# Graph attention layer: head products in 512 columns for high and low parts together, and the second attention's target logits by way of HBM

**Profiler page.** How to read it: one execution, slowest core, us unless ns; L and a number is a source line. 1 busy time by engine, 2 the same in 40 slices (tenths; PEclk the granted TensorE clock), 3 DMA queues, 4 the chain that set the end, 5 groups by cost and what they waited for, 6 DMA issues and landing times.

```text
span 2095.0 us, 43798 instructions
## 1 busy us (share of the span) xinstructions
PE 2058.5 (98%) x14895; PEld 1841.4 (88%) x14895; DVE 1414.6 (68%) x3097; ACT 952.1 (45%) x2223; POOL 785.2 (37%) x892
## 2 busy tenths in 40 slices
PE   5999999999999999999999999999999999999997
PEld 4888888888888888888888888888888889999997
DVE  4766666666666666666666666666666578888887
ACT  4544444444444444444444444444444445555554
POOL 3522222222222222222222222222222247777766
PEclk9999999999999999999999999999999999999999
DMA  7111111111111111111111111111110124344342
GB/s 288 28 38 38 37 37 37 36 36 38 40 39 38 39 36 36 36 36 36 36 36 36 36 36 36 36 36 36 36 36 27 68 81 146 124 134 137 121 147 93
DMA packets 109798, 126.56 MB, mean 60 GB/s; under 512 B 44864, under 2 KB 52928, under 8 KB 109760
## 3 DMA queue, kind: packets, MB, share of 16 engines
q1 hardware_dynamic: 109760, 126.06, 19.8%
HBM read 91.45 MB, written 34.57 MB: 60 GB/s over the span
## 4 chain that ended last, share of the span: by engine, by line
PE 96%; DVE 1%; POOL 1%; issue 1%; DMA 1%; ACT 0%; SPq 0%; POOLq 0%; DVEq 0%; ACTq 0%
PE h_ps L519 12%; PE t_ps L533 12%; PE h_ps L520 12%; PE h_ps L521 12%; PE t_ps L534 11%; PE t_ps L535 11%; PE h_ps L619 3%; PE h_ps L621 3%; PE h_ps L620 3%; PE t_ps L633 3%; PE t_ps L634 2%; PE t_ps L635 2%; PE x_ps L500 2%; PE t_ps L500 1%; PE h_ps L500 1%; PE x_ps L437 1%
## 5 line engine op out<-in xcount | busy, mean ns | idle before, releaser
L1288 POOL TENSOR_TENSOR h_lo<-h_full,h_hi 128x256 fp32r<-128x256 f32 x512 | 383.4, 749 | 1142.4 <-ACT h_hi L811 1137.6
L519 PE MATMUL h_ps<-g_hi,wh_hi 128*128 128x256 f32 x2048 | 590.6, 288 | 1.5 <-DVE g_lo L1025 0.8
L521 PE MATMUL h_ps<-g_hi,wh_lo 128*128 128x256 f32 x2048 | 578.3, 282 | 0.0
L520 PE MATMUL h_ps<-g_lo,wh_hi 128*128 128x256 f32 x2048 | 577.7, 282 | 0.0
L1100 DVE TENSOR_SCALAR h_full<-h_full 128x256 f32<-128x256 f32 x512 | 175.9, 344 | 459.5 <-ACT h_full L780 456.5
L780 ACT ACTIVATE h_full<-h_ps 128x256 f32<-128x256 f32 x512 | 196.0, 383 | 521.3 <-PE h_ps L521 518.5
L519 PEld LDWEIGHTS h_ps<-g_hi,wh_hi 128*128 128x128 f32 x2048 | 388.3, 190 | 39.7 <-DVE h_full L1102 1.2
L520 PEld LDWEIGHTS h_ps<-g_lo,wh_hi 128*128 128x128 f32 x2048 | 388.2, 190 | 29.5
L533 PE MATMUL t_ps<-wo_hi,h_hi 128*128 128x512 f32 x1024 | 412.1, 402 | 0.0
L534 PE MATMUL t_ps<-wo_lo,h_hi 128*128 128x512 f32 x1024 | 405.6, 396 | 0.0
L535 PE MATMUL t_ps<-wo_hi,h_lo 128*128 128x512 f32 x1024 | 398.9, 390 | 0.0
(11 more groups left out here) (169 smaller groups left out, 3335.3 us busy)
## 6 DMA issues: line engine op xcount, KB each, us to landing
mid<-o_buf SPq DMA_DIRECT2D x64, 256.0 KB, 2.0
o_in<-mid SPq DMA_DIRECT2D x32, 512.0 KB, 3.7
x_again<-in_x SPq DMA_DIRECT2D x32, 512.0 KB, 5.2
out<-res SPq DMA_DIRECT2D x64, 256.0 KB, 5.2
x_t_next<-in_x_t SPq DMA_DIRECT2D x62, 256.0 KB, 2.8
x_raw<-in_x SPq DMA_DIRECT2D x62, 256.0 KB, 2.9
attn<-f_mid SPq DMA_DIRECT2D x62, 128.0 KB, 4.2
wt_raw<-in_w_heads_t SPq DMA_DIRECT2D x4, 1024.0 KB, 9.2
```

The source lines that it names most:

```text
L519: mm(to, w_hi, g_hi[:, h, ft, :], start=ft == 0, stop=False)
L520: mm(to, w_hi, g_lo[:, h, ft, :], start=False, stop=False)
L521: last = mm(to, w_lo, g_hi[:, h, ft, :], start=False, stop=ft == FT - 1)
L1288: tt(h_lo[:, v % RING, :], h_full[:, v % RING, :], h_hi[:, v % RING, :].bitcast(F32), ALU.subtract)\
```

**Timings so far.**

| | before |
|---|---|
| median of 3 runs | 2095.03 us (2094.34 to 2095.79) |
| profiled execution | 2096.82 us, span 2095.0 us, mean granted clock 0.999 |
| busy PE / PEld | 2058.5 (98%) / 1841.4 (88%) |
| busy DVE / ACT / POOL | 1414.6 (68%) / 952.1 (45%) / 785.2 (37%) |
| busy tenths of DVE, 40 slices | 4766666666666666666666666666666578888887 |
| chain that ended last | PE 96%; DVE 1%; POOL 1%; issue 1%; DMA 1% |

**Computes.**

```python
def gat(x, adj, W, a):                      # x [B,N,F], W [H,F,O], a [H,2O]
    Wh = einsum('bnf,hfo->bhno', x, W)
    f1 = einsum('bhno,ho->bhn', Wh, a[:, :O])
    f2 = einsum('bhno,ho->bhn', Wh, a[:, O:])
    e = leaky(f1[:, :, :, None] + f2[:, :, None, :])
    attn = softmax(where(adj > 0, e, -1e9))
    return einsum('bhnm,bhmo->bhno', attn, Wh)

h = elu(gat(x, adj, W_heads, a_heads))      # four heads, joined to [B,N,2048]
out = elu(gat(h, adj, W_out, a_out))        # one head: the second attention
y = relu(out @ w1 + b1) @ w2 + b2 + out
result = layernorm(x + layernorm(y) * gamma + beta)
```

**Modification.** High and low parts of g become one tensor, and one matmul with 512 columns multiplies both with the high weights, into two halves of a PSUM bank; the low weights still add 256 columns to the first half. ScalarE copies the second half to SBUF, VectorE adds the first half to it, and the elu works on that sum. The rounding of a head tile moves behind the next tile's copy. In all chunks but the last, the target logits of the second attention are written to HBM as a 128x2 tensor and read back broadcast over the rows; before, GpSimd built a diagonal matrix and TensorE spread it. Several steps of the second attention move one head tile later.

```diff
-        g_hi = sb("g_hi", [P, NH, FT, T], F32R)
-        g_lo = sb("g_lo", [P, NH, FT, T], F32R)
+        g_both = sb("g_both", [P, 2, NH, FT, T], F32R)
...
+        g_hi, g_lo = (g_both[:, k, :, :, :] for k in range(2))
+        h_sum = attn[:, 1, :, :, :].rearrange("p a h n -> p (a h n)").rearrange("p (k n) -> p k n", k=2)
+        l_rows = o_buf[:, 0:N * CP]
...
+            def logits2_to_memory(c):
+                sp.wait_ge(logits2_done, c + 1)
+                sp.dma_start(l_mid, logits2[:, 1, :]).then_inc(l_out, 16)
+
+            def logits2_from_memory(c):
+                sp.wait_ge(l_out, (c + 1) * 16)
+                for b, rows in enumerate(both_halves):
+                    sp.dma_start(l_rows[rows, :], l_by_batch[b].partition_broadcast(N)).then_inc(l_in, 16)
...
-                    f_from_memory(c + 1)
+                if not first:
+                    logits2_to_memory(c - 1)
+                if not last:
+                    f2_from_memory(c + 1)
+                if not first:
+                    logits2_from_memory(c - 1)
+                if not last:
+                    f1_from_memory(c + 1)
...
                 if 0 in parts:
-                    after(pe, h_elu, c * TILES + v - 1)
+                    after(pe, h_summed, c * TILES + v - 1)
-                    mm(to, w_hi, g_hi[:, h, ft, :], start=ft == 0, stop=False)
-                    mm(to, w_hi, g_lo[:, h, ft, :], start=False, stop=False)
-                    last = mm(to, w_lo, g_hi[:, h, ft, :], start=False, stop=ft == FT - 1)
+                    if ft == 0:
+                        mm(both, w_hi, g_both[:, :, h, ft, :], start=True, stop=False)
+                    mm(both[:, 0, :], w_lo, g_hi[:, h, ft, :], start=False, stop=False)
+                    if ft:
+                        last = mm(both, w_hi, g_both[:, :, h, ft, :], start=False, stop=ft == FT - 1)
...
                     if not first:
-                        if v == 3:
-                            spread2(c - 1, True)
...
-                    act.activation(h_full[:, v % RING, :], h_ps[v % 2][:, 0:T], exp).then_inc(h_exp, 1)
+                    act.activation(h_sum[:, v % 2, :], h_ps[v % 2][:, T:2 * T], copy).then_inc(h_low_done, 1)
+                    if v:
+                        h_round(c, v - 1)
+                    act.wait_ge(h_summed, n + 1)
+                    after(act, t_done, n - LAG)
+                    act.activation(h_full[:, v % RING, :], h_sum[:, v % 2, :], exp).then_inc(h_exp, 1)
-                        if v == 5:
+                        if v == 6:
                             exps2(c - 1)
...
+                    dve.wait_ge(h_low_done, n + 1)
+                    tt(total, h_ps[v % 2][:, 0:T], total, ALU.add).then_inc(h_summed, 1)
+                    if early:
+                        between(c, par, v, first, last)
+                    dve.wait_ge(h_exp, n + 1)
                     ts(full, full, 1.0, -1.0, ALU.min, ALU.add).then_inc(h_min, 1)
-                    tt(full, h_ps[v % 2][:, 0:T], full, ALU.max).then_inc(h_elu, 1)
+                    dve.wait_ge(h_min, n + 1)
+                    tt(full, total, full, ALU.max).then_inc(h_elu, 1)
...
-                dve.wait_ge(spread2_ps, c + 1)
+                if at_end:
+                    dve.wait_ge(spread2_ps, 1)
+                else:
+                    dve.wait_ge(l_in, (c + 1) * 32)
...
-                    if v == 1 and not first:
-                        diagonal2(c - 1)
```

More of the change, by code:

```diff
@@ L20, with build @@
 import numpy as np
-def build(nc, x, x_t, adj, w_heads, w_heads_t, a_heads, w_out, a_out, w1, b1, w2, b2, gamma, beta, mid, f_mid, out):
+def build(nc, x, x_t, adj, w_heads, w_heads_t, a_heads, w_out, a_out, w1, b1, w2, b2, gamma, beta, mid, f_mid, l_mid, out):
     import concourse.bass as bass
@@ L184, in build @@
         x_in, x_t_in, mid_out = sem("x_in"), sem("x_t_in"), sem("mid_out")
+        l_out, l_in = sem("l_out"), sem("l_in")
         x_t_next_in, f_out, f1_in, f2_in = sem("x_t_next_in"), sem("f_out"), sem("f1_in"), sem("f2_in")
@@ L210, in build @@
         g_ps, g_hi_done, g_lo_done = sem("g_ps"), sem("g_hi_done"), sem("g_lo_done")
+        h_low_done, h_summed = sem("h_low_done"), sem("h_summed")
         h_ps_done, h_exp, h_min, h_elu, h_hi_done, h_lo_done, t_done = (
@@ L282, in build @@
         has_second = lambda c: not isinstance(c, int) or c + 2 < CHUNKS
+        l_by_batch = l_mid.rearrange("(b n) a -> b (n a)", b=2)
         f_by_batch = f_mid.rearrange("(a b r) n -> b a r n", a=CP, b=2)
@@ L324, in f_to_memory, with f2_from_memory @@
                 sp.dma_start(f_mid, f_cols[:, :]).then_inc(f_out, 16)
-            def f_from_memory(c):
+            def f2_from_memory(c):
                 sp.wait_ge(f_out, c * 16)
@@ L331, in f_from_memory, with f1_from_memory @@
                                  f2_rows.partition_broadcast(N)).then_inc(f2_in, 16)
+            def f1_from_memory(c):
                 for b, rows in enumerate(both_halves):
@@ L491, in gather @@
                 elif u == 1:
-                    after(pe, h_elu, c * TILES)
+                    after(pe, h_summed, c * TILES)
                 elif u == 2:
@@ L507, in head @@
                 h, ot = v // OT, v % OT
-                to = h_ps[v % 2][:, 0:T]
+                both = h_ps[v % 2][:, :].rearrange("p (k n) -> p k n", k=2)
                 if 0 in parts:
-                    after(pe, h_elu, c * TILES + v - 1)
+                    after(pe, h_summed, c * TILES + v - 1)
                     if v == 1:
@@ L537, in add_out, with spread2_last @@
                     last.then_inc(t_done, 1)
[L539 to L544, removed]
+            def spread2_last():
+                pe.wait_ge(diag2_done, 1)
+                pe.wait_ge(o_elu, LAST * CP)
                 mm(x_ps[1][:, 0:P], same_batch.bitcast(F32), attn2[:, :, :], start=True, stop=True)\
@@ L549, in transpose_attn2 @@
                 pe.wait_ge(attn2_done, c + 1)
+                after(pe, o_elu, c * CP)
                 for p in range(CP):
@@ L642, in ff_iteration @@
                     if zeroth and dt == 3:
-                        spread2(LAST, False)
+                        spread2_last()
                     if second and dt == 1:
@@ L772, in head_round, with h_round @@
                 act.activation(wh_hi[:, h, ft, :], wh_raw[:, h, ft, :], copy).then_inc(wh_hi_done, 1)
+            def h_round(c, v):
+                act.wait_ge(h_elu, c * TILES + v + 1)
+                act.activation(h_hi[:, v % RING, :], h_full[:, v % RING, :], copy).then_inc(h_hi_done, 1)
             def iteration(c, par, first, last):
@@ L777, in iteration @@
                 for v in range(TILES):
-                    act.wait_ge(h_ps_done, c * TILES + v + 1)
-                    after(act, t_done, c * TILES + v - LAG)
-                    act.activation(h_full[:, v % RING, :], h_ps[v % 2][:, 0:T], exp).then_inc(h_exp, 1)
+                    n = c * TILES + v
+                    if not first and not last and v == 2:
+                        f_cols_out(c + 1)
+                    act.wait_ge(h_ps_done, n + 1)
+                    after(act, h_elu, n - 1)
+                    act.activation(h_sum[:, v % 2, :], h_ps[v % 2][:, T:2 * T], copy).then_inc(h_low_done, 1)
[4 more added lines that the diff above has]
+                    act.activation(h_full[:, v % RING, :], h_sum[:, v % 2, :], exp).then_inc(h_exp, 1)
                     if first:
@@ L783, in iteration @@
                             wo_round(k)
-                    if not first and not last and v == 2:
-                        f_cols_out(c + 1)
                     if not first:
-                        if v == 2:
+                        if v == 3:
                             act.wait_ge(logits2_done, c)
                             t_round(c - 1, 1 - par, 0)
-                        if v == 5:
+                        if v == 6:
                             exps2(c - 1)
@@ L809, in iteration @@
                         weights_round(v - (TILES - FT))
-                    act.wait_ge(h_elu, c * TILES + v + 1)
-                    act.activation(h_hi[:, v % RING, :], h_full[:, v % RING, :], copy).then_inc(h_hi_done, 1)
                     if first and v == 4:
                         f_cols_out(c + 1)
+                h_round(c, TILES - 1)
             def weights_round(ft):
@@ L1031, in logits2_of @@
                     after(dve, mid_out, c * CP * 16)
-                    after(dve, diag2_done, c)
                 base = c * (2 * CP - 1 + 6)
@@ L1045, in scores2 @@
                 sc, flat = attn2[:, :, :], attn2[:, :, :].rearrange("p a n -> p (a n)")
-                dve.wait_ge(spread2_ps, c + 1)
+                at_end = isinstance(c, int) and c == LAST
+                if at_end:
+                    dve.wait_ge(spread2_ps, 1)
+                else:
+                    dve.wait_ge(l_in, (c + 1) * 32)
                 dve.wait_ge(logits2_done, c + 1)
```

(71 more changed lines are left out.)

**After the run.** The edit hardly moved the run time (+0.25%).

The changed kernel takes 2101.02 us (median of 8 runs, 2098.39 to 2102.57) beside 2094.71 us for the kernel before (8 runs, 2093.48 to 2096.93): a ratio of 1.0025, 95% interval 1.0016 to 1.0034. It became slower by a quarter of a per cent where a gain of 14 us was forecast. The profiled execution took 2100.19 us, with a span of 2098.2 us and a mean granted clock of 0.993.

What follows compares the result with a forecast made beforehand. The prediction took TensorE, busy in 98% of the span, as the bound. From 2095 us it took 7 us for merged columns and 7 us for the spreading matmul, giving 2081 us, range 2068 to 2098.

Steps and rivals of the forecast that it cites:

- TensorE sets the time, so only its spacing and its waits count: Where the change acts: TensorE is busy in 98% of the span, so only its own spacing or waits count.
- Merging two 256-column matmuls gains about 7 us in all: Head tiles: one 512-column matmul for two of 256 gains 0.007 us per half tile, 7 us in all, perhaps 3 to 14.
- Taking the spreading matmul out of 31 chunks gains 7 us: Second attention, all chunks but the last: without the spreading matmul TensorE saves 0.22 us in each of 31, 7 us.
- The added copy and addition lie beside TensorE and fit: Head tiles: VectorE's 425 ns addition (busy share under 0.8) and ScalarE's 383 ns copy were expected to fit beside TensorE.
- The trip has more than two tiles' time: Second attention: the logits' two trips through HBM have more than two tiles' time before VectorE reads them.
- The strongest way to the other side: Late trip holds VectorE, elu and transposes; TensorE stands 1.5 us in each of 31 chunks: about 2128 us; slower given 0.13.

**Why the forecast of a gain was wrong.**

The main cause of the slowdown is the merged head's longer elu. High and low products now come out side by side, so every head tile needs a copy on ScalarE (382 ns) and an addition on VectorE (419 ns) one after the other before the elu. Where VectorE is full or a stage waits for the last tile, this stops TensorE. With only the head merged, and the second attention's target logits spread by TensorE instead of going through HBM, the kernel took 2105.01 us, 9.3 us over the 2095.67 us of the kernel before. With the old head form put back where the longer elu hurts, in the first chunk and in the last tile of each chunk, the changed kernel took 2078.89 us instead of 2101.02.

**"TensorE sets the time, so only its spacing and its waits count": right.** The gain in spacing is there. A clean tile fell from 2.82 to 2.77 us, though averaged over a chunk the gain is smaller (next step).

**"Merging two 256-column matmuls gains about 7 us in all": right in kind, about half the size.** With the last tile of each chunk in the old form, chunks lie 51.15 us apart; with the trip through HBM alone, 51.59. That is 0.44 us for 15 merged tiles, 0.03 us a tile and about 15 us for 512 tiles, just above the 3 to 14 us that were given. Two rows rounded to 0.01 us were too coarse for it. The Trainium skill's page "TensorE: Matmul & The Clock Gate", section "Back-to-back issue gap", gives 262 cycles for a single isolated matmul of 256 columns and 518 for one of 512, so 6 cycles or 2.5 ns saved per pair at 2.4 GHz; an estimate from it is 2048 times 2.5 ns, 5 us. The rows here are longer than that (0.118 and 0.233 us a matmul), and the measurement decides.

**"Taking the spreading matmul out of 31 chunks gains 7 us": right.** The trip put alone into the kernel before gave 2088.76 us, 6.9 us less.

**"The added copy and addition lie beside TensorE and fit": wrong, and this is the step that failed.** The durations were right and so was the busy share of under 0.8. But the share was an average over a run with other stretches in it, and three of them had no room. For the later rounding, too, the forecast asked only whether the head products come in time for TensorE, and not what else stands behind the longer elu on ScalarE and VectorE.

- *The first chunk*, 54.40 us before and 61.95 after. There VectorE also splits W_out, and GpSimd splits head weights. Both kernels ran it at TensorE's 1.2 GHz level until 47 to 48 us (256-column matmuls 0.21 us apart, 0.12 us after), so the clock does not make the difference. The rows of one such tile in the changed kernel, on VectorE, GpSimd and ScalarE:

```profile
61.42 0.42 DVE L1177 TENSOR_TENSOR attn<-h_ps,attn 128x256 f32<-128x256 f32 x1
...
61.87 0.42 ACT L814 ACTIVATE h_full<-attn 128x256 f32<-128x256 f32 x1 [0.52 <-DVE attn L1177]
...
62.12 1.30 POOL L1326 TENSOR_TENSOR wh_lo<-wh_raw,wh_hi 128x512 fp32r<-128x512 f32 x1
...
62.32 1.25 DVE L1181 TENSOR_SCALAR h_full<-h_full 128x256 f32<-128x256 f32 x1 [0.48 <-ACT h_full L814]
...
63.60 0.43 DVE L1183 TENSOR_TENSOR h_full<-attn,h_full 128x256 f32<-128x256 f32 x1
...
63.95 0.68 DVE L1126 TENSOR_TENSOR wo_lo<-wo_raw,wo_hi 128x512 fp32r<-128x512 f32 x1
...
64.55 0.42 DVE L1177 TENSOR_TENSOR attn<-h_ps,attn 128x256 f32<-128x256 f32 x1
```

  Read from one addition (61.42) to the next (64.55): 3.13 us, more than the 2.82 us of TensorE's tile before, and of them VectorE waits only 0.48. With the same work in another order that wait was gone, VectorE was busy 9.90 of 10 us, a tile still took 3.1 us and the kernel 2099.09 us: so it is the amount of work on VectorE, stretched by GpSimd's, and not the wait. Putting the old head form back in this chunk alone gave 2089.79 us.
- *The chunk's boundary*, in 30 chunks. The next chunk's g is split by ScalarE and VectorE after they are done with the last head tiles. That splitting began 1.01 us after the start of the gather in the kernel before, and 2.15 or 2.33 us after it in the changed one, and TensorE waited for g: 10.73 or 10.93 us by turns from last to first head tile instead of 10.58, and 1.64 instead of 1.53 for the first. On average that is 0.24 + 0.11 = 0.35 us, 10.5 us in 30 chunks. With the last tile of each chunk in the old form the kernel took 2085.34 us, and the two distances were 10.58 and 1.53 again; VectorE also waited less for the logits read back from HBM, 10.9 us in total instead of 28.4, which may be why the gain is 15.7 us and not 10.5. That wait is not the last tile's doing: with the old form in the first chunk alone it was 10.8 us as well.
- *The end of the last chunk.* Between 1655 and 1705 us TensorE waited 1.4 us for the low part of a head tile and 2.0 us before transposing an input of the dense layers; before the change its waits there were 0.3 us in all. From the last gather to the end the kernel with the trip alone took 450.4 us, about as before (450.8), and the kernels with the merged head 452.9 to 454.9, so the loss goes with the merged head, whether or not the last tile has the old form. Why it arises is read from the traces; no run isolated it.

**"The trip has more than two tiles' time": too tight, at small cost.** In the changed kernel VectorE waited in all 30 chunks for the read, 28.4 us in total and 2.4 at most, in the one profile taken of it; the kernel that differs from it in the order of the first chunk alone waited in 14 chunks, 10.6 us. Why the two differ is open. The trip's two transfers (KB each, median us from issue to landing):

```profile
o_buf<-l_mid SPq DMA_DIRECT2D x62, 32.0 KB, 2.9
...
l_mid<-logits SPq DMA_DIRECT2D x31, 1.0 KB, 3.2
```

  In four chunks the second attention then came late enough for TensorE to wait for its transposes, and they lasted 52.0 to 53.0 us instead of 51.4 to 51.6, between 4 and 5 us together. With the old head around it the same lateness (42.0 us of waits) cost next to nothing.

**The strongest way to the other side, as it was named** (the late trip stops TensorE in every chunk, 2128 us), was not what happened: the kernel without the trip is the slower one, 2105.01 us.

**What to carry to other kernels.**

When TensorE's work is traded for steps on other engines, judge their room in the tightest stretches, the first pass with its preparation and the hand-over from one chunk to the next, not by a busy share over the run. A change of form that pays in the steady state need not be used everywhere: here 47 of 512 tiles in the old form turned a loss of 6 us into a gain of 16. And look at what an operation reads after the change: a maximum that now has both inputs in SBUF met GpSimd, the old one did not.

**What the runs showed of the hardware.**

VectorE's 128x256 steps vary with GpSimd's work and with where their inputs lie. The elu's first step, in and out of SBUF, took 0.29 us alone (at 46.04 us of the changed kernel) and 1.25 us when GpSimd split weights (62.12 to 63.42 us above). The maximum of two SBUF inputs took 0.43 us alone (63.60 us above) and, in the kernel with the first chunk in another order, 1.40 us beside 1.34 us of GpSimd's. The old maximum, with one input in PSUM, did not feel it, as the kernel before shows:

```profile
67.13 1.34 POOL L1282 TENSOR_TENSOR wh_lo<-wh_raw,wh_hi 128x512 fp32r<-128x512 f32 x1
...
67.35 0.43 DVE L1102 TENSOR_TENSOR h_full<-h_ps,h_full 128x256 f32<-128x256 f32 x1
```

The Trainium skill's page "SBUF — State Buffer", section "Who interferes with whom", says that a VectorE instruction with two SBUF inputs contends with a GpSimd one that reads SBUF, that one with a single SBUF input outside the 2-port modes does not, and that tensor_scalar can use such a mode; the three durations agree.

The granted clock of the first stretch is not safely read from the printed figure. For 42 to 46 us of the kernel before 1.00 is printed, but its 256-column matmuls start 0.21 us apart, as they do in the kernel with the trip alone, where 0.50 is printed; from 48 us on they start 0.12 us apart. Two kernels with the same code in chunk 0, one at the lower level until 48 us and one at the higher from 41 us or earlier, took 54.39 and 52.14 us for it.
